# Softplus by ScalarE's own function, and five of sixteen B products on GpSimd, in a selective-scan block

## The edit

ScalarE's own softplus function, from a table set of its own, replaces the sequence of Abs, Relu, Exp, Ln, Identity, Identity and Relu on ScalarE and three sums on GpSimd (for the first unit four operations on VectorE). It reads each half of `dt` from its PSUM bank and writes it ready to SBUF. A table load stands before the two calls and one behind them. Both halves stand in one slot at offset (-12, 1), where before they were read out at (-13, 0) and (-12, 0). GpSimd makes the B products of states 0, 3, 6, 9 and 12, VectorE those of the other eleven. Some slots of later stages move.

```diff
+SOFTPLUS_SET = "softplus"
-POOL_STATES = (0, 4, 7)
+POOL_STATES = (0, 3, 6, 9, 12)
...
-    "x_load": (-64, 0), "bc_store": (-13, 0), "out_store": (66, 0),
+    "x_load": (-64, 0), "bc_store": (-13, 0), "out_store": (70, 0),
-    "soft_gap": (-10, 0), "soft_sum": (-9, 0), "dt_sum": (-6, 0), "dtu": (-5, 0), "x1_add": (30, 0), "out_add": (65, 0),
+    "dtu": (-6, 0), "x1_add": (29, 0), "out_add": (69, 0),
-    "z_out1": (-17, 0), "silu": (-16, 1), "low": (-14, 0), "dt_out0": (-13, 0), "dt_out1": (-12, 0),
-    "soft_exp": (-12, 1), "soft_ln": (-11, 0), "soft_lin": (-11, 1), "soft_relu": (-7, 1), "dtu_copy": (-2, 1),
-    "x1_scale": (28, 1), "f_scale": (43, 1), "ft": (45, 1), "key_out": (47, 0), "key_sq": (47, 1),
-    "tanh": (48, 1), "o_scale": (62, 1),
+    "z_out1": (-17, 0), "silu": (-16, 1), "low": (-14, 0), "soft": (-12, 1), "dtu_copy": (-2, 1),
+    "x1_scale": (25, 0), "f_scale": (43, 0), "ft": (45, 1), "key_out": (47, 0), "key_sq": (47, 1),
+    "tanh": (48, 1), "o_scale": (67, 0),
...
+        def dt_ready(engine, u):
+            for half in range(HALVES):
+                engine.wait_ge(drained[bank_of(f"dt{half}", u)], count_of(f"dt{half}", u))
...
-                u = unit_at("soft_gap", t)
...
-                    nc.gpsimd.tensor_tensor(soft_l[:], soft_w[:], soft_l[:], ALU.subtract).then_inc(gap_made, 1)
...
-                    nc.gpsimd.tensor_tensor(dt[:, u % 2], dt[:, u % 2], soft_e[:], ALU.add).then_inc(sum_made, 1)
...
-                    nc.gpsimd.tensor_tensor(dt[:, u % 2], dt[:, u % 2], soft_l[:], ALU.subtract).then_inc(dt_made, 1)
                 u = unit_at("dtu", t)
                 if u is not None and u > 0:
-                    pool.wait_ge(dt_made, u + 1)
+                    dt_ready(pool, u)
                     pool.wait_ge(silu_made, u + 1)
                     wait(pool, dtu_copied, u)
+                    wait(pool, dbu_pool, pool_made(S * u - 1))
...
-                for half in range(HALVES):
-                    u = unit_at(f"dt_out{half}", t, slot)
...
-                        nc.scalar.activation(soft_e[:, half], misc[b][:], ACT.Abs,
-                                             bias=dt_bias[:, half:half + 1]).then_inc(abs_made, 1)
-                        nc.scalar.activation(dt[:, u % 2, half], misc[b][:], ACT.Relu,
-                                             bias=dt_bias[:, half:half + 1]).then_inc(drained[b], 1)
...
+                u = unit_at("soft", t, slot)
+                if u is not None:
+                    if u > 0:
+                        nc.scalar.preload_act_table_set(SOFTPLUS_SET)
+                    wait(act, dtu_made, u - 1)
+                    for half in range(HALVES):
+                        evacuate(f"dt{half}", u, dt[:, u % 2, half], ACT.Softplus, bias=dt_bias[:, half:half + 1])
+                    nc.scalar.preload_act_table_set(EXP_LN_SET)
...
-            def first_softplus():
...
+            def first_dtu():
+                dt_ready(dve, 0)
                 dve.wait_ge(silu_made, 1)
                 nc.vector.tensor_tensor(dtu[:], dt[:, 0], xz[:, 0, 0], ALU.mult).then_inc(dtu_made, 1)
```

More of the change, by code:

```diff
@@ L68 @@
     ("z_out1", 1): (1, 0), ("silu", 1): (1, 1), ("xproj", 1): (2, 1), ("low", 1): (3, 0), ("bc_store", 1): (4, 0),
-    ("dt0", 1): (3, 1), ("dt1", 1): (4, 0), ("dt_out0", 1): (4, 0), ("dt_out1", 1): (5, 0), ("soft_exp", 1): (5, 1),
-    ("soft_ln", 1): (6, 0), ("soft_lin", 1): (6, 1), ("soft_gap", 1): (7, 0), ("soft_sum", 1): (8, 0),
-    ("soft_relu", 1): (10, 1), ("dt_sum", 1): (11, 0), ("dtu", 1): (12, 0), ("dtu_copy", 0): (1, 0),
+    ("dt0", 1): (3, 1), ("dt1", 1): (4, 0), ("soft", 1): (5, 0), ("dtu_copy", 0): (1, 0),
     ("log_var", 1): (-23, 0), ("rstd", 1): (-23, 1),
 }
-FIRST_SILU, FIRST_SOFTPLUS = (-19, 1), -5
+FIRST_SILU, FIRST_DTU = (-19, 1), -5
 FRONT_WEIGHTS, REST_WEIGHTS, TURN_REST, FIRST_Z_OUT = -46, -30, -24, -18
@@ L102, in pool_makes_at @@
 def pool_makes_at(t):
-    return [made for made in (t + POOL_AHEAD, t + POOL_AHEAD - 1)
-            if 0 <= made < STEPS and by_pool(made) and (made == S) == (made != t + POOL_AHEAD)]
+    made = t + POOL_AHEAD
+    return [made] if 0 <= made < STEPS and by_pool(made) else []
 def by_pool(t):
@@ L175, in mamba_sandwich @@
         low = sb("low", [P, L])
-        soft_e = sb("soft_e", [P, HALVES, L])
-        soft_w = sb("soft_w", [P, HALVES, L])
-        soft_l = sb("soft_l", [P, HALVES, L])
         dt = sb("dt", [P, 2, HALVES, L])
@@ L221, in mamba_sandwich @@
         hn_made, silu_made = sem("hn_made"), sem("silu_made")
-        abs_made, e_made, lw_made = sem("abs_made"), sem("e_made"), sem("lw_made")
-        sum_made, gap_made, gap_cut, dt_made = sem("sum_made"), sem("gap_made"), sem("gap_cut"), sem("dt_made")
         dtu_made, dtu_copied = sem("dtu_made"), sem("dtu_copied")
-        first_silu, first_ln, first_soft = sem("first_silu"), sem("first_ln"), sem("first_soft")
+        first_silu = sem("first_silu")
         da_made, dbu_dve, dbu_pool = sem("da_made"), sem("dbu_dve"), sem("dbu_pool")
@@ L321, in _ @@
                     shift_of(p)
-                u = unit_at("soft_gap", t)
-                if u is not None and u > 0:
-                    pool.wait_ge(lw_made, 3 * u)
-                    nc.gpsimd.tensor_tensor(soft_l[:], soft_w[:], soft_l[:], ALU.subtract).then_inc(gap_made, 1)
-                u = unit_at("soft_sum", t)
-                if u is not None and u > 0:
-                    pool.wait_ge(e_made, u + 1)
-                    for half in range(HALVES):
-                        pool.wait_ge(drained[bank_of(f"dt{half}", u)], count_of(f"dt{half}", u))
-                    nc.gpsimd.tensor_tensor(dt[:, u % 2], dt[:, u % 2], soft_e[:], ALU.add).then_inc(sum_made, 1)
[L332 to L335, removed]
-                    nc.gpsimd.tensor_tensor(dt[:, u % 2], dt[:, u % 2], soft_l[:], ALU.subtract).then_inc(dt_made, 1)
                 u = unit_at("dtu", t)
                 if u is not None and u > 0:
-                    pool.wait_ge(dt_made, u + 1)
+                    dt_ready(pool, u)
                     pool.wait_ge(silu_made, u + 1)
                     wait(pool, dtu_copied, u)
+                    wait(pool, dbu_pool, pool_made(S * u - 1))
                     nc.gpsimd.tensor_tensor(dtu[:], dt[:, u % 2], xz[:, u % XZ_RING, 0],
@@ L413, in side_work @@
                     evacuate("xproj", u, low[:], ACT.Identity)
-                for half in range(HALVES):
-                    u = unit_at(f"dt_out{half}", t, slot)
[L416 to L419, removed]
-                        nc.scalar.activation(soft_e[:, half], misc[b][:], ACT.Abs,
-                                             bias=dt_bias[:, half:half + 1]).then_inc(abs_made, 1)
-                        nc.scalar.activation(dt[:, u % 2, half], misc[b][:], ACT.Relu,
-                                             bias=dt_bias[:, half:half + 1]).then_inc(drained[b], 1)
-                u = unit_at("soft_exp", t, slot)
-                if u is not None:
[L426 to L440, removed]
+                u = unit_at("soft", t, slot)
+                if u is not None:
+                    if u > 0:
[4 more added lines that the diff above has]
+                    nc.scalar.preload_act_table_set(EXP_LN_SET)
                 u = unit_at("hn", t, slot)
@@ L459, in side_work @@
                     rstd(p)
[L460 to L463, removed]
                 u = unit_at("dtu_copy", t, slot)
@@ L511, in side_work @@
                     nc.scalar.activation(xz[:, 0, 0], xz[:, 0, 0], ACT.Silu).then_inc(silu_made, 1)
-                    nc.scalar.preload_act_table_set(EXP_LN_SET)
+                    nc.scalar.preload_act_table_set(SOFTPLUS_SET)
                 for half in range(HALVES):
@@ L548, in _ @@
                         if s == 0 and half == 0:
-                            act.wait_ge(dt_made, u + 1)
+                            dt_ready(act, u)
                         if t == 0 and half == 0:
@@ L695, in _ @@
                         nc.vector.tensor_copy(xz[:, 0, 1, half], misc[b][:]).then_inc(drained[b], 1)
-                if t == FIRST_SOFTPLUS:
-                    first_softplus()
+                if t == FIRST_DTU:
+                    first_dtu()
                 side_work(t, 0)
```

## The computation

```python
xc = silu(causal_depthwise_conv(xin, conv_w, conv_b))
dt, Bm, Cm = split(xc @ x_proj_w.T, [8, 24])
dt = softplus(dt @ dt_proj_w.T + dt_proj_b)        # 512 x 256
A = -exp(A_log)                                    # 256 x 16
dA  = exp(dt[..., None] * A)                       # one 512 x 256 array per state
dBu = (dt * xc)[..., None] * Bm[:, None, :]        # the "B products"
h[l] = dA[l] * h[l-1] + dBu[l]                     # scan along the 512 positions
y = sum over states of h * Cm  +  xc * D
y = (y * silu(z)) @ out_proj_w.T
```

## Baseline

| | before |
|---|---|
| median of 3 runs | 1010.87 us (1010.06 to 1013.69) |
| the profiled execution's own time | 1012.78 us |
| its span | 1011.0 us, mean granted TensorE clock 0.957 |
| VectorE busy | 916.7 us (91%) |
| GpSimd busy | 888.6 us (88%) |
| TensorE busy | 849.2 us (84%) |
| ScalarE busy | 752.5 us (74%) |
| first scan starts, last scan ends | 40.6 us, 962.7 us |
| VectorE scans waiting for `da`, 200 to 800 us | 18.1 us in 40 waits, longest 0.8 us |

### Its profile

How to read it: one execution, slowest core, us unless ns; L and a number is a source line. 1 busy time by engine, 2 the same in 40 slices (tenths; PEclk the granted TensorE clock), 3 DMA queues, 4 the chain that set the end, 5 groups by cost and what they waited for, 6 DMA issues and landing times. The chain is left out here.

```text
span 1011.0 us, 9248 instructions
## 1 busy us (share of the span) xinstructions
PE 849.2 (84%) x2387; PEld 396.8 (39%) x2387; DVE 916.7 (91%) x984; ACT 752.5 (74%) x1252; POOL 888.6 (88%) x423
## 2 busy tenths in 40 slices
PE   6587788889989898998989898998989899787673
PEld 3233333344444444344434434443434444333242
DVE  4689999999999999999999999999999999999931
ACT  4775867777978878787877878797787878674646
POOL 0379899999999999999999999999999999999731
PEclk9889999999999999999999999999999999989887
DMA  2534444444443545444454544535353545445200
GB/s 68 180 129 147 162 159 162 145 147 158 153 162 124 190 150 164 143 160 148 149 182 140 171 144 140 175 136 179 125 180 126 162 141 159 146 142 173 70 11 31
DMA packets 55894, 144.91 MB, mean 143 GB/s; under 512 B 5114, under 2 KB 22562, under 8 KB 55842
## 3 DMA queue, kind: packets, MB, share of 16 engines
q1 hardware_dynamic: 54466, 144.30, 43.4%
q10 hardware_dynamic: 1376, 0.03, 0.1%
HBM read 139.08 MB, written 5.24 MB: 143 GB/s over the span
## 5 line engine op out<-in xcount | busy, mean ns | idle before, releaser
L311 POOL TENSOR_TENSOR prod<-h,bc 128x1024 f32<-128x1024 f32 x256 | 601.8, 2368 | 50.3 <-DVE h L709 50.2
L709 DVE TENSOR_TENSOR_SCAN h<-da,dbu 128x512 f32<-128x512 f32 x512 | 597.6, 1208 | 28.1 <-ACT da L554 28.1
L762 PE MATMUL y_acc<-prod,ident 128*128 128x512 f32 x1024 | 498.8, 620 | 36.2 <-POOL prod L311 36.1
L554 ACT ACTIVATE da<-dt,neg_a 128x512 f32<-128x512 f32 x512 | 350.2, 686 | 216.1 <-DVE h L709 214.7
L762 PEld LDWEIGHTS y_acc<-prod,ident 128*128 128x128 f32 x1024 | 195.8, 200 | 275.7 <-issue 194.0
L637 DVE TENSOR_TENSOR dbu<-dtu_ps,bc 128x1024 f32<-128x1024 f32 x205 | 246.4, 1202 | 2.2 <-issue 2.2
L820 PE MATMUL misc<-hT,tap_wT 128*128 128x512 f32 (+3 forms) x256 | 124.2, 603 | 3.8 <-ACT hT L376 3.3
L317 POOL TENSOR_TENSOR dbu<-dtu,bc 128x1024 f32<-128x1024 f32 x47 | 112.5, 2393 | 0.0
L820 PEld LDWEIGHTS misc<-hT,tap_wT 128*128 128x128 f32 x256 | 47.9, 192 | 69.8 <-issue 54.3
L303 POOL TENSOR_TENSOR shift<-neg_mean,r 128x16 f32<-128x16 f32 x22 | 5.8, 262 | 57.4 <-ACT r L397 57.4
L758 PE MATMUL y_acc<-xz,diag_d 128*128 128x512 f32 x64 | 32.4, 630 | 23.5 <-DVE yg L648 23.5
(11 more groups left out here) (102 smaller groups left out, 864.9 us busy)
## 6 DMA issues: line engine op xcount, KB each, us to landing
bc<-bc_scratch SPq DMA_DIRECT2D x128, 1024.0 KB, 5.4
xr<-in_L_attn_x SPq DMA_DIRECT2D x16, 256.0 KB, 3.3
out<-o SPq DMA_DIRECT2D x16, 256.0 KB, 5.1
bc_scratch<-low SPq DMA_DIRECT2D x16, 64.0 KB, 5.0
h<-in_L_attn_in_proj_w SPq DMA_DIRECT2D x1, 256.0 KB, 3.7
h<-in_L_attn_out_proj_w SPq DMA_DIRECT2D x1, 128.0 KB
h<-in_L_ffn_W_r SPq DMA_DIRECT2D x1, 64.0 KB
h<-in_L_ffn_W_k SPq DMA_DIRECT2D x1, 64.0 KB
```

Of the source, the lines that this page charges most:

```text
L311: nc.gpsimd.tensor_tensor(prod[:, t % PROD_RING], h[:, t % H_RING], c_row(t), ALU.mult).then_inc(prod_made, 1)
L554: nc.scalar.activation(da[:, half], dt[:, u % 2, half], ACT.Exp, scale=neg_a[:, half, s:s + 1]).then_inc(da_made, 1)
L709: nc.vector.tensor_tensor_scan(h[:, t % H_RING, half], da[:, half], dbu[:, t % DBU_RING, half], 0.0, ALU.mult, ALU.add).then_inc(scanned, 1)
L762: last = nc.tensor.matmul(y_acc[:, half], ident[:], prod[:, t % PROD_RING, half], start=False, stop=(s == S - 1))
```

## On the chip

The edit cost 2.9% of the run time.

| | before | after |
|---|---|---|
| median | 1010.77 us (1010.06 to 1013.69) | 1041.29 us (1039.41 to 1041.62) |
| ratio | | 1.0292, 95% interval 1.0269 to 1.0316 |
| the profiled execution's own time, its span | 1012.78 us, 1011.0 us | 1041.57 us, 1039.8 us |
| VectorE busy, idle (span less busy) | 916.7 us, 94.3 us | 874.9 us, 164.9 us |
| GpSimd busy | 888.6 us | 857.1 us |

The kernel became 2.9% slower, although every engine is busy for less time. The page of the kernel after gives these engine totals and, of its costliest groups, the products on VectorE and GpSimd that answer to the earlier trace rows, and the scan and the read of the output projection.

A forecast was written before the change was run, and what follows sets the result against it. VectorE, with the stricter order of work, and GpSimd were taken to set the pace; 1011 - 38 (products) - 5 (start) - 3 (stalls) + 22 (projection wait) = 987 us, with coupling loss 988 us, range 972 to 1002.

The forecast's parts named there:

- VectorE and GpSimd set the pace and both are relieved: Steady part: VectorE busy 112.39 and GpSimd 112.00 of 116 us; VectorE loses 38 us of work, GpSimd 30 us.
- 32 products off VectorE are worth 38 us: VectorE's B products: 2 of 13 a unit go, 32 in all at 1.20 us, taking 38 us off the time.
- The wait for the projection: VectorE's read of the output projection: PSUM bank drained late behind a table load, 1.4 us a unit, 22 us in all.
- the softplus block nearly fits in its step's slack: ScalarE's two table loads and two calls, 3.9 us in all, nearly fit in the slack of their step.
- the feared slow call: Softplus call costing several times the old read-out: scans stall some 4 us a unit, 1025 us; slower overall given 0.08.
- short stalls of the old softplus sequence, 3 us, vanish: Old short stalls of the softplus sequence, an estimated 3 us, were to vanish.
- The start: The first unit's softplus leaves VectorE's start, saving an estimated 5 us.
- the sum: Whole kernel: 1011 - 38 - 5 - 3 + 22 = 987 us, said as 988 us for a little coupling loss.

## Looking back

### Why the prediction was wrong

The forecast was 988 us (972 to 1002), faster by about 2%; measured were 1041.29 us against 1010.77 us.

**The main cause.** VectorE sets the pace through an in-order queue. Its work fell by 41.8 us (916.7 to 874.9 us busy), but its idle time rose by 70.6 us. 46.2 us of that are the wait for the output projection, whose PSUM bank is now held until ScalarE's late softplus call, behind a table load; 22.6 us are scans waiting for ScalarE's exponentials. With the softplus one step earlier and nothing else changed, the wait for the projection fell from 47.7 to 4.8 us and the kernel took 1014.54 us. Most of the waiting comes from where the work stands: with the softplus one step earlier, the scaling `x1_scale` back in its old slot and the five products at states 0, 4, 7, 10 and 13, the same operations took 984.45 us, and VectorE idled 107.2 us instead of 164.9 us.

**That VectorE and GpSimd set the pace and both are relieved** was right as to the relief: both had less to do, by 41.8 and 31.5 us. But the pace was no longer theirs alone: at up to three places in a unit VectorE stood waiting for ScalarE or TensorE.

**That 32 products off VectorE are worth 38 us** was right as work and wrong as time. The prediction took this busy time off the span as if no wait of the queue would grow by it. Two of the five states whose products went to GpSimd had their products on VectorE just ahead of a wait: that behind the Silu block (ScalarE's Silu and gate between two table loads) and that for the projection; taking them away only made VectorE arrive earlier. With three products on GpSimd again the changed kernel took 1037.11 us, 4 us less, with 35.6 us more work on VectorE.

**The wait for the projection**, put at 1.4 us a unit and 22 us in all, was the right mechanism and mis-sized: 2.70 us in most units, 4.05 to 4.44 us in four, 47.7 us in all. The estimate set the late bank against the time at which VectorE came to read in the kernel before, but VectorE now came earlier, since its product in the step ahead (that of state 6) had gone to GpSimd. With the five products at states 0, 4, 7, 10 and 13 and nothing else changed, which gives VectorE that product back, the wait was 1.57 us in the seven units whose projection ran at full clock, close to the 1.4 us. And in four units of the changed kernel the projection ran at a lower TensorE clock, some 6.5 us of the 47.7 us. The timeline of the changed kernel, TensorE's lines and VectorE's read, then the busy time by stretch around them (columns: start:end, length, PE, PEld, DVE, ACT, POOL, granted clock, DMA share, GB/s):

```profile
527.84 2.02 PE L754 MATMUL misc<-out_wT,yg 128*128 128x128 f32 x16 [3.09 <-ACT dt L359]
...
588.23 3.75 PE L754 MATMUL misc<-out_wT,yg 128*128 128x128 f32 x16 [3.09 <-ACT dt L359]
...
592.03 1.12 DVE L605 SCALAR_TENSOR_TENSOR v<-xr,r,misc 128x128 f32<-128x128 f32 x4 [4.43 <-PE misc L754]
```
```profile
580.00:585.00 5.00, 3.53 (x8) 1.44 (x8) 5.00 (x7) 2.66 (x6) 4.67 (x2) 1.00 0.60 223
585.00:590.00 5.00, 1.91 (x9) 1.80 (x9) 2.59 (x3) 4.54 (x6) 4.56 (x2) 0.76 0.21 65
590.00:595.00 5.00, 5.00 (x15) 3.21 (x14) 2.97 (x6) 1.28 (x2) 0.09 (x1) 0.56 0.54 148
```

The same sixteen matmuls took 3.75 instead of 2.02 us after TensorE had idled 3.09 us for the bank, with the granted clock at 0.76 of full speed between 585 and 590 us and at 0.56 between 590 and 595 us, so for much of that time at the lower of its two levels (1.2 GHz). That made VectorE's wait 4.43 instead of 2.70 us there. The Trainium skill ("TensorE: Matmul & The Clock Gate", Part 1) says that the throttled clock is the default and activity releases it. In these four units this trace fits, with 3.09 us of idle time ahead of the slow projection, but the same 3.09 us left the projection at full clock (2.02 us) in five other units.

**That the softplus block nearly fits in its step's slack** was right as to its length, put at 3.9 us: 1.28 + 1.27 + 1.28 us on the timeline, with 684 ns for a call; the feared slow call did not come. The Trainium skill ("ScalarE: Activation LUTs", What ACT_TABLE_LOAD costs) has 1283 ns for a load and some 1380 ns of drain beside it. The load agrees at 1283 ns; no such drain is seen, the call behind it starting 1.29 us after the load's start. But the slack had been made by VectorE's products. With the block one step earlier, ahead of a step without one, the scans waited 1.32 us a unit behind it; in the 984.45 us kernel, where it stands at the same place and VectorE has the product of that step again, they waited 0.21 us.

**That short stalls of the old softplus sequence, 3 us, vanish** came true and settled nothing: the kernel before waited 0.18 us behind that sequence in fourteen units, 2.5 us in all, and the kernel after has no such wait. What the prediction left out is that other waits of the scans would grow. In all, their waits for exponentials rose from 28.1 to 50.7 us: 1.88 instead of 0.77 us a unit behind the Silu block, and 1.30 us at `x1_scale`, which the change moved three steps earlier, where ScalarE stood 1.67 us for a result of GpSimd's. The prediction did not look at that move at all. With it undone alone the kernel took 1029.06 us.

**The start** gave 2 us and not 5: the first scan began at 38.6 us instead of 40.6 us, because with softplus out of the way VectorE waited 4.5 us for the B and C rows to land.

In short, the step that failed is the sum: it subtracted work from the path and priced one new wait by the old arrival time, where the waits had to be found again for the new order of work. The work taken off was put at 38 + 5 = 43 us and came to 41.8 us; the change in waiting was put at 22 - 3 = 19 us and came to 70.6 us. By terms the measured span is 1011.0 - 41.8 + 46.2 + 22.6 + 1.8 (VectorE's other idle time) = 1039.8 us.

### What to carry to other kernels

Taking an operation off the engine that sets the pace helps only where that engine does not then wait; look at what stands right behind the operation in its queue, and take work from steps with nothing to wait for. When a read-out of a shared PSUM bank is moved, find the next fill of that bank and who reads it in order: here a bank that stood filled for 9 us in each unit left VectorE waiting 47.7 us in all, though the call that empties it takes 0.68 us. When several waits lie near one another, mend them together before judging: here the three moves alone gave 27 us, 12 us and nothing, and all three together 57 us.

### What was not expected of the hardware

Softplus as a single call took 684 ns for 128x512 from PSUM, as long as the Relu read-out before it (678 ns) although here it came from a table set of its own. A switch of table set cost just the load, 1.28 us, without a visible drain. And the output projection ran at a lower granted clock in four of the units after 3.09 us of TensorE idling, but not in five others after the same gap; with Relu in place of softplus and the two table loads of its block gone, the gap was 1.7 us or less and the projections seen between 400 and 880 us all took 2.02 us. The clock also fell elsewhere, with shorter gaps ahead: to 0.65 between 236 and 240 us in the kernel before, where TensorE had idled 2.23 us, and to 0.57 between 543 and 547 us in the kernel after, with gaps of 1.29 and 0.61 us. Why one gap is followed by a fall and another is not stays open.
